# Two-layer graph network: the message loop of layer 1 without branches, with the sums of the last group ahead of the gather of the next

**Profile.** How to read it: one execution, slowest core, us unless ns; L and a number is a source line. 1 busy time by engine, 2 the same in 40 slices (tenths; PEclk the granted TensorE clock), 3 DMA queues, 4 the chain that set the end, 5 groups by cost and what they waited for, 6 DMA issues and landing times. The chain is left out here.

```text
span 11343.3 us, 231284 instructions
## 1 busy us (share of the span) xinstructions
PE 8317.6 (73%) x62880; PEld 6382.6 (56%) x62881; DVE 5921.7 (52%) x18169; ACT 2173.0 (19%) x7321; POOL 7694.9 (68%) x7653
## 2 busy tenths in 40 slices
PE   4777755666555565566566665999999999999999
PEld 3666633333333333333355554888888888888885
DVE  6999953333333333333399985444444444444443
ACT  0000011111111111111177751111111111111111
POOL 3666657777777777777755540777777777777771
PEclk9999965555555655655655555555555555555555
DMA  6500022232222222222244432333333333333331
GB/s 247 233 0 0 0 63 75 76 77 76 75 75 74 75 75 75 76 76 75 67 111 111 111 98 77 91 86 86 87 86 86 86 87 86 86 86 86 86 82 34
DMA packets 614478, 946.79 MB, mean 83 GB/s; under 512 B 191566, under 2 KB 368073, under 8 KB 614189
## 3 DMA queue, kind: packets, MB, share of 16 engines
q1 hardware_dynamic: 414442, 637.16, 19.2%
q0 software_dynamic: 200000, 309.20, 9.9%
HBM read 688.50 MB, written 257.25 MB: 83 GB/s over the span
## 5 line engine op out<-in xcount | busy, mean ns | idle before, releaser
L1209 POOL DMA_INDIRECT tables<-a_half,src_i x3125 | 3044.9, 974 | 1271.0 <-issue 948.5
L811 POOL DMA_INDIRECT moved<-tables,place x3125 | 3155.1, 1010 | 1021.2 <-issue 1019.9
L780 PE MATMUL ps_place<-place_hot,ones_bf 128*128 128x392 bf16 (+3 forms) x4996 | 1171.8, 384 | 1566.9 <-DVE place_hot L743 1566.7
L780 PEld LDWEIGHTS ps_place<-place_hot,ones_bf 128*128 128x128 bf16 x4996 | 554.1, 130 | 2235.3 <-DVE place_hot L743 1925.6
L1330 PE MATMUL ps_msum<-tables,src_cols 128*128 128x64 f32 x6250 | 1497.8, 427 | 0.0
L1330 PEld LDWEIGHTS ps_msum<-tables,src_cols 128*128 128x128 f32 x6250 | 1380.3, 329 | 136.7 <-issue 136.7
L1234 DVE TENSOR_TENSOR src_cols<-ps_pre,tables 128x640 f32<-128x640 f32 x625 | 515.2, 824 | 1699.8 <-DMA tables<-a_half,src_i 1697.3
L801 ACT ACTIVATE tables<-ps_rows,edge_cols 128x64 f32<-128x64 f32 x3125 | 709.9, 319 | 3379.0 <-DMA moved<-tables,place 3309.6
L550 POOL TENSOR_TENSOR tables<-hi_hot,edge_cols 128x490 f32<-128x490 bf16 x625 | 853.2, 1365 | 472.8 <-DVE hi_hot L559 472.8
L725 DVE CAST place<-place_f 128x5 int32<-128x5 f32 x625 | 109.3, 175 | 2022.2 <-DMA moved<-tables,place 2021.8
L1311 ACT ACTIVATE src_cols<-src_cols 128x640 f32<-128x640 f32 x625 | 460.4, 737 | 3486.6 <-DVE src_cols L1234 3486.6
(11 more groups left out here) (218 smaller groups left out, 11670.3 us busy)
## 6 DMA issues: line engine op xcount, KB each, us to landing
dst_rows<-in_dst SPq DMA_DIRECT2D x625, 320.0 KB, 3.5
tables<-moved SPq DMA_DIRECT2D x723, 162.5 KB, 2.2
moved<-sums SPq DMA_DIRECT2D x180, 650.0 KB, 11.0
m_dst_rows<-in_dst SPq DMA_DIRECT2D x625, 160.0 KB
moved<-tables,place POOLq DMA_INDIRECT x3125, 2.6
tables<-a_half,src_i POOLq DMA_INDIRECT x3125
b_rows<-b_half SPq DMA_DIRECT2D x625, 48.0 KB
attr_rows<-attr_parts SPq DMA_DIRECT2D x625, 11.2 KB
```

Source lines behind the costliest of these rows:

```text
L780: return pe.matmul(ps_place[:, j0:j1, :], stationary[:, :], hot, start=False, stop=False, skip_group_check=True)
L811: pool.indirect_dma_start(out=moved[:, :], out_offset=bass.IndirectOffsetOnAxis(ap=place[:, s, j:j + 1], axis=0), in_=rows[:, s, j, :], in ...
L1209: pool.indirect_dma_start(out=a_rows[:, s, j, :], out_offset=None, in_=a_dram[:, :], in_offset=bass.IndirectOffsetOnAxis(ap=src_i[:, s, j: ...
```

**Old kernel.**

| what | value |
|---|---|
| median of the runs | 11351.46 us |
| profiled execution, its own time | 11345.19 us |
| its span | 11343.3 us |
| message loop, from its first indirect DMA (7051.47) to its last DVE addition (11062.15 + 0.20) | 4010.9 us |
| first DVE pass of the loop's block over 128x3125 elements (src_f, at 7046.92) | 3.42 us |
| GpSimd's indirect DMA of the loop, at its quickest / median (8000 to 10000 us) | 940 / 944 ns |

**Computes.**

```python
# layer 0: degree-normalised sum of x over the edges, a 64x64 matrix, residual, layer norm
# layer 1, on its result x (12500 nodes, 400000 edges sorted by dst):
m = jnp.concatenate([x[src], x[dst], edge_attr], axis=-1)
m = jax.nn.relu(m @ W1.T + b1) @ W2.T + b2        # hidden width 128
aggr = jnp.zeros_like(x).at[dst].add(m)
# then a GRU cell of aggr and x, residual, layer norm
```

**Patch.**

- The branches for further blocks leave the loop. A second loop of its own (further_blocks) stands behind it, under one branch that is taken if any group has a further block. The gather no longer ends with a marking product (ps_mark); its last product raises the semaphore.
- node_hot for the five tiles is made by one comparison of the lanes with dst minus base, and a reduction over the five tiles (hot_sum) follows it. The counts are then one product with ones, not five. dst minus base is made once ahead of the loop, over 128x3125 elements.
- TensorE's loop is unrolled by 2 instead of 4 and does the sums of g-1 first, then the attribute's terms and the gather for g. It loads no bases. Loads of edge rows have two slots instead of four.

```diff
-            def body(g, s, use, blocks):
-                h = s % 2
+            def sum_group(g, h):
                 pe.wait_ge(node_hot_made, g + 1)
                 pe.wait_ge(relued, g + 1)
-                products(h).then_inc(summed, 1)
...
+                sum_at_nodes(pe, h).then_inc(summed, 1)
+
+            def body(g, h, use, _):
+
+                if not is_first(g):
+                    sum_group(g - 1, 1 - h)
 
                 wait(pe, added, g - 1)
-                pe.wait_ge(rows_in[s], use * 48 + 48)
...
-                extra_blocks(pe, blocks[s + 2], extra)
-
-                pe.matmul(ps_mark[:, 0:1], ones_bf[:, :], ones_bf[:, 0:1], start=True, stop=True).then_inc(gathered, 1)
-                if not is_first(g):
-                    sum_blocks(g - 1, 1 - h, blocks[s + 1])
-            over_groups(pe, NG, body, lambda g0, n: load_blocks(pe, rel_tab, regs, g0, n))
+                pe.wait_ge(rows_in[h], use * 48 + 48)
+                attribute_terms(pe, h, h)
+                pe.wait_ge(hot_made, g + 1)
+                gather_b(pe, h, h).then_inc(gathered, 1)
+            over_groups(pe, NG, body, slots=2)
+            sum_group(NG - 1, (NG - 1) % 2)
...
+        def sum_at_nodes(pe, h):
+            pe.matmul(ps_sum[0:1, h, C:2 * C], ones[:, 0:1], hot_sum[:, h, :], start=True, stop=True)
+            for j in range(G):
+                last = pe.matmul(ps_sum[:, h, 0:C], hidden[:, h, j, :], node_hot[:, h, j, :], start=(j == 0), stop=(j == G - 1))
+            return last
+
+        def make_node_hot(dve, h, rel):
+            return dve.tensor_tensor(node_hot[:, h, :, :], lane_row[:, 0:C].unsqueeze(1).to_broadcast([P, G, C]),
+                                     rel.unsqueeze(2).to_broadcast([P, G, C]), ALU.is_equal)
+
+        def make_hot_sum(dve, h):
+            return dve.tensor_reduce(hot_sum[:, h, :], node_hot[:, h, :, :].rearrange("p j c -> p c j"), AX_X, ALU.add)
...
+            def nodes_of(g, h):
+                make_node_hot(dve, h, cols(dst_rel, g * G, G)).then_inc(node_made, 1)
+                dve.wait_ge(node_made, g + 1)
+                make_hot_sum(dve, h).then_inc(node_hot_made, 1)
+
+            def pre(g, s, use):
                 dve.wait_ge(a_in[s], use * (16 * G) + 16 * G)
                 dve.wait_ge(gathered, g + 1)
 
                 wait(dve, summed, g - 1)
...
+                add_pre(dve, s, s % 2).then_inc(added, 1)
...
                 if not is_first(g):
-                    make_node_hot(g - 1, 1 - h, cols(base_col, g - 1, 1), node_hot_made)
-                    add_pre(*last_of(g, s, use))
+                    nodes_of(g - 1, 1 - h)
+                    pre(*last_of(g, s, use))
                     if not (isinstance(g, int) and g < 2):
-                        keep_first(g - 2, h, blocks[s])
-                    sum_extras(g - 1, blocks[s + 1])
+                        keep(g - 2, h, bases[s])
```

More of the change, by code:

```diff
@@ L190, in program @@
         counts_row = tables[0:1, 0:2 * NB_ROWS].bitcast(F32)
-        messages(nc, dst, attr9, lane_row, node_id, base_col, base_lane, block_col, ones_bf, ones, src_flat, src_hi, src_lo, weight, dst_f, c_parts, rel_tab, sums, counts_row, tables[:, 2 * NB_ROWS:], a_dram, b_dram)
+        messages(nc, dst, attr9, lane_row, base_col, base_lane, block_col, ones, src_flat, src_hi, src_lo, weight, dst_f, c_parts, rel_tab, sums, counts_row, tables[:, 2 * NB_ROWS:], a_dram, b_dram)
         update(nc, eps, x1_dram, x1T_dram, sums, counts_row, tables, src_flat, edge_cols[:, :, :].rearrange("p a b -> p (a b)"), W2_T, b2_row, Wih_x, Whh_x, out)
@@ L1122, in _, with load_bases, over_extra_blocks, messages @@
             sp.wait_ge(stored[1], 64 * (NU // 2))
[L1125 to L1150, removed]
+def load_bases(eng, rel_tab, regs, g0, count):
+    eng.load(regs[0:count], rel_tab[0:1, 1, bass.ds(g0 + 2, count)])
+    return [eng.snap(r).with_bounds(min_val=0, max_val=N - 1) for r in regs[0:count]]
+def over_extra_blocks(eng, rel_tab, regs, body):
+    eng.load(regs[0:1], rel_tab[0:1, 0, NG + 1:NG + 2])
+    last = eng.snap(regs[0]).with_bounds(min_val=0, max_val=(1 << 30) - 1)
+    total = eng.snap(eng.snap(last & 0x1FFFF) + (last >> 17))
+    with eng.If(total > 0):
+        with eng.Fori(0, NG) as g:
+            eng.load(regs[1:2], rel_tab[0:1, 0, bass.ds(g + 2, 1)])
+            eng.load(regs[2:3], rel_tab[0:1, 1, bass.ds(g + 2, 1)])
+            v = eng.snap(regs[1]).with_bounds(min_val=0, max_val=(1 << 30) - 1)
+            base = eng.snap(regs[2]).with_bounds(min_val=0, max_val=N - 1)
+            x0 = eng.snap(v & 0x1FFFF)
+            x1 = eng.snap(x0 + (v >> 17))
+            with eng.Fori(x0, x1) as x:
+                k = (x - x0 + 1).with_bounds(min_val=1, max_val=KB - 1)
+                body(g, x, k, (base + k * C).with_bounds(min_val=0, max_val=N - 1))
+def messages(nc, dst, attr9, lane_row, base_col, base_lane, block_col, ones, src_flat, src_hi, src_lo, src_f, dst_rel, c_parts, rel_tab, sums, counts_row, spare, a_dram, b_dram):
     with ExitStack() as ctx:
@@ L1157, in sem @@
             return ctx.enter_context(nc.semaphore(name))
[L1159 to L1162, removed]
+        dst_rows = sb("m_dst_rows", [C, 2, GE], I32)
+        attr_rows = sb("attr_rows", [9, 2, GE], BF16)
+        b_rows = sb("b_rows", [C, 2, 3 * HD], BF16)
+        hot_at = sb("hot_at", [P, 1], F32)
@@ L1168, in messages @@
+        dst_hot = spare[0:C, 2 * S * G * HD + 4 * G * C:2 * S * G * HD + 4 * G * C + 2 * GE].rearrange("p (a b) -> p a b", a=2)
         hidden = src_flat[:, 0:4 * G * HD].bitcast(F32).rearrange("p (a b c) -> p a b c", a=2, b=G)
         ps_pre = ctx.enter_context(nc.psum_tensor("ps_pre", [P, 2, 1024], F32))
-        ps_sum = ctx.enter_context(nc.psum_tensor("ps_msum", [P, 3, 512], F32))
-        ps_mark = ctx.enter_context(nc.psum_tensor("ps_mark", [P, 512], F32))
-        rows_in = [sem(f"edge_rows_in{s}") for s in range(S)]
+        ps_sum = ctx.enter_context(nc.psum_tensor("ps_msum", [P, 2, 512], F32))
@@ new lines, in attribute_terms, with gather_b @@
+        def attribute_terms(pe, slot, h):
+            for j in range(G):
+                pe.matmul(ps_pre[:, h, j * HD:(j + 1) * HD], attr_rows[:, slot, j * P:(j + 1) * P], c_parts[:, :],
+                          start=j in (0, 4), stop=False, skip_group_check=True)
+        def gather_b(pe, slot, h):
+            for j in range(G):
+                for i in range(3):
+                    last = pe.matmul(ps_pre[:, h, j * HD:(j + 1) * HD], dst_hot[:, h, j * P:(j + 1) * P],
+                                     b_rows[:, slot, i * HD:(i + 1) * HD], start=False, stop=False, skip_group_check=True)
+            return last
@@ new lines, in make_hot_sum, with add_pre, add_sums @@
+        def make_hot_sum(dve, h):
+            return dve.tensor_reduce(hot_sum[:, h, :], node_hot[:, h, :, :].rearrange("p j c -> p c j"), AX_X, ALU.add)
+        def add_pre(dve, s, h):
+            return dve.tensor_tensor(hidden[:, h, :, :], split3(ps_pre[:, h, 0:G * HD], G), a_rows[:, s, :, :], ALU.add)
+        def add_sums(dve, h, start):
+            here = cols(sums, start, C)
+            there = counts_row[:, bass.ds(start, C)]
+            dve.tensor_tensor(there, there, ps_sum[0:1, h, C:2 * C], ALU.add)
+            return dve.tensor_tensor(here, here, ps_sum[:, h, 0:C], ALU.add)
@@ new lines, in relu @@
+        def relu(act, h):
+            return act.activation(hidden[:, h, :, :], hidden[:, h, :, :], ACT.Relu)
+        every_group(nc, dst, attr9, base_lane, base_col, dst_rel, b_dram, a_dram, rel_tab, dst_rows, attr_rows, b_rows, dst_hot, src_i, a_rows, sums, counts_row, src_f, src_hi, src_lo,
+                    attribute_terms, gather_b, sum_at_nodes, make_node_hot, make_hot_sum, add_pre, add_sums, relu)
+        further_blocks(nc, dst, attr9, base_lane, block_col, dst_rel, b_dram, a_dram, rel_tab, dst_rows, attr_rows, b_rows, dst_hot, hot_at, rel_at, src_i, a_rows, src_f,
+                       attribute_terms, gather_b, sum_at_nodes, make_node_hot, make_hot_sum, add_pre, add_sums, relu)
@@ L1173, in messages, with every_group, sem @@
+def every_group(nc, dst, attr9, base_lane, base_col, dst_rel, b_dram, a_dram, rel_tab, dst_rows, attr_rows, b_rows, dst_hot, src_i, a_rows, sums, counts_row, src_f, src_hi, src_lo,
+                attribute_terms, gather_b, sum_at_nodes, make_node_hot, make_hot_sum, add_pre, add_sums, relu):
+    with ExitStack() as ctx:
+        def sem(name):
+            return ctx.enter_context(nc.semaphore(name))
+        rows_in = [sem(f"edge_rows_in{s}") for s in range(2)]
         a_in = [sem(f"a_rows_in{s}") for s in range(S)]
@@ L1185, in _, with body @@
         def _(sp):
-            regs = [sp.alloc_register(f"msg_sp{i}") for i in range(2 * (S + 2))]
-            def body(g, s, use, blocks):
[L1189 to L1200, removed]
+            regs = [sp.alloc_register(f"msg_sp{i}") for i in range(2)]
+            def body(g, h, use, bases):
```

(143 more changed lines are left out.)

21 lines of the change are left out of this document (8 added, 13 removed).

**Forecast.** GpSimd's DMAs paced the loop before (3993 us); the new order's closed chain, 6.87 us times 625, is 4294 us, so +301 us, plus some 7 us: about 11650 us, range 11500 to 11780.

**After the run.** Change in run time: +3.0%.

| | before | after |
|---|---|---|
| median | 11345.15 us (8 runs) | 11688.56 us (8 runs, 11673.65 to 11707.39) |
| ratio | | 1.0303, 95% interval 1.0291 to 1.0314 |
| span of the profiled execution | 11343.3 us | 11673.5 us |
| from the first add_pre to the last | 7080.54 to 11056.58 | 7076.86 to 11385.81 |
| period of the message loop (the above / 624) | 6.372 us | 6.905 us |

The kernel became 3.0% slower, 343 us by the medians. The two profiled executions differ by 330.2 us. In them the loop's 624 periods take 333 us more (4309.0 against 3976.0 us), entering the loop 5.2 us more (from the first VectorE pass to the first add_pre 33.6 us before, 38.8 after) and leaving it 0.8 us more; what lies ahead of the loop, which the change does not touch, took 8.9 us less in the second (its first VectorE pass starts at 7038.03, before at 7046.92).

What follows compares the result with a forecast made beforehand.

Steps and rivals of the forecast that it cites:

- The sum of the chain: Message loop: add_pre, ReLU and hand-over, ones, sums, attribute's terms, gather and the step to the next add_pre, 6.87 us a group.
- The term for the ones: TensorE's product with ones in the loop: about 0.23 us a group, down from 1.15 us.
- that for the gather and hand-over: End of the loop's chain: gather 1.78 us, then about 0.15 us to the next add_pre.
- TensorE's lighter work: Four fifths of the products with ones and the marking product leave the loop: some 1 us less a group, buying little alone.
- VectorE's new operations disturbed GpSimd's DMAs less: GpSimd's indirect DMAs in the loop fall at most from 974 to 944 ns, 94 us in all.
- a full clock for TensorE: Idle TensorE granted 2.4 GHz: its 5.1 us in the chain become about 2.6, time about 11300 us; chance of faster 0.12.
- The small terms: Pass over 128x3125 elements (3.4 us) and the second block's entry (4 us): some 7 us more.

**Why the prediction was right, and where its reason was incomplete.**

**The main cause.** With the sums of group g-1 ahead of the gather of group g (the new order; with the gather first it is the old), TensorE's gather, VectorE's add_pre, ScalarE's ReLU and TensorE's sums form a closed chain of 6.9 us a group, longer than the 6.37 us at which GpSimd's indirect DMAs paced the loop before. The period rose from 6.372 to 6.905 us, and 624 periods make 333 of the 343 us lost. Moving the sums ahead in the kernel before, and nothing else, cost 923 us (12240.66 against 11317.86 us, one run each; the five products with ones then lie in the chain as well). Five more products of 128 columns ahead of each gather cost 344 to 370 us in the new order (one run) and nothing measurable in the old (ratio 1.0259 against 1.0253).

**The forecast of the time.** It was 11650 us, between 11500 and 11780; measured were 11688.56 us. The sum of the chain was 6.87 us a group; in the trace it is 6.88 us, and the average period is 6.905. The loop was to lose 301 us and lost 333: 15 us of the difference are the chain's (4309.0 against 4294 us), 17 us come of taking GpSimd's 3993 us for the loop of before, where from the first add_pre to the last it is 3976.0. The chain's sum could be taken from the timeline of before, since the order changes which durations follow each other and hardly the durations. The term for the ones was put too low (0.23 us, measured 0.31), that for the gather and hand-over too high (1.93, measured 1.87).

**What the change removes.** The prediction said that TensorE's lighter work would by itself buy little, GpSimd being the pace. TensorE went from 94% to 73% busy in the loop, and no kernel with the gather first became faster than the one before. In the new order the lighter work does count, since it lies in the chain: the period is 6.905 us with it and 7.87 us with the order changed alone.

**What failed: the effect on GpSimd.** The prediction granted up to 94 us if VectorE's new operations disturbed GpSimd's DMAs less, and named GpSimd's pace, with less disturbance, as what would return were the chain not there. Where GpSimd sets the pace the opposite is true. With the old order and the rest of the change kept, the kernel still took 11659.42 us (ratio 1.0253), because the DMAs averaged 1066 ns instead of 974, 286 us in all. The single comparison over 320 elements is what makes them longer: with five operations of 64 elements in its place the ratio fell to 1.0071; leaving out the reduction changed nothing (1.0249). The last 0.7% of that kernel, 80 us, go with 79 us more of GpSimd's DMAs than in the kernel before: 26 us are two long DMAs at the start of the loop, 53 us come of more DMAs meeting VectorE's pass for dst_hot, 592 over 1 us against 419 before.

The two limits, 6.9 us of chain and 6.8 us of GpSimd, do not add up, since the longer one hides the other. While the order is new, the comparison costs nothing (1.0298 without it, 1.0303 with it). That also holds for the way out that the prediction named, a full clock for TensorE: the chain would have shortened, but by this the time would have stopped near 11660 us and not at 11300 (an estimate from the run with the old order; the full clock was never granted in the loop). The clock stayed at half in the whole loop, at 73% busy as at 94%.

**The false trail.** The longest wait in the profile after, VectorE's for the rows of b_half (813 us in 2000), was new and fitted the halved slots of the edge rows. Giving back four slots for the edge rows removed it and left the ratio at 1.0304; the same time was then waited for the gather. In that run GpSimd, too, had no idle time left (6.90 us a group), so it shows that the slots alone were no brake, and not what they would give to a kernel without the long DMAs.

**The small terms.** The further VectorE pass ahead of the loop and the entry of the second block of code were put at 7 us; entry and exit of the loop cost 5.2 + 0.8 = 6.0 us more.

**What to carry to other kernels.**

In a software pipeline write out, for each order of an engine's work, the circle of waits that leads back to the same instruction, with start-to-start times from the trace; if it is longer than the present pace, it becomes the pace, however idle each engine is. To see whether an engine's work is in that circle, add some of it: the same five products cost their full time in one order and nothing in the other. When undoing a step does not bring the time back, look for a second limit close behind before giving up the first; crossing the two changes, four kernels in all, shows both.

**What the runs showed of the hardware that was not expected.**

**Some of VectorE's passes hold GpSimd's indirect DMAs.** A DMA normally takes 0.94 us on GpSimd. With the order put back, one started at 9013.61 while VectorE compared for dst_hot (9013.44 to 9013.97), the comparison for node_hot followed without a gap to 9014.37, and the DMA ended at 9015.20, 0.83 us after it; so it took 1.59 us. It is as if nearly the whole DMA began anew once VectorE let go. Later operations, the reduction of 0.70 us or add_pre from PSUM, did not hold it: in the changed kernel's loop 403 DMAs began within a reduction and 538 within an add_pre, and none of them took over 1 us. A DMA that started just ahead of a dst_hot pass was not held either (in the changed kernel one at 9007.27 with the pass at 9007.27 took 0.94 us).

The pass for dst_hot holds by itself, and did so in the kernel before: of 444 DMAs that began within it, 407 took over 1 us, and they ended 0.82 us after the pass. The single comparison holds by itself too. The last group of the run with the old order has no dst_hot pass (L1192 is the comparison, L1196 the reduction, L1251 GpSimd's DMA):

```profile
11357.29 0.49 DVE L1192 TENSOR_TENSOR tables<-lane_row,edge_cols 128x320 f32<-128x320 bf16 x1
11357.48 1.13 POOL L1251 DMA_INDIRECT tables<-a_half,src_i  x1 [0.30 <-issue]
11357.82 0.69 DVE L1196 TENSOR_REDUCE hot_sum<-tables 128x64 f32<-128x320 f32 x1
```

In the changed kernel 85 DMAs began as the comparison began, while the last hundredths of dst_hot still ran; all 85 were held, to 0.82 us after the comparison. With the five short operations in the new order 38 began so and none was held. With five short operations behind dst_hot the DMAs were held only to about the end of dst_hot (1.32 us in the trace for one that started at 9008.84, dst_hot ending at 9009.26).

The Trainium skill, page "GPSIMD Engine Reference", section "Key points", says that GpSimd shares its SBUF interfaces with VectorE, in contention with VectorE instructions in a 2-port perf mode or with two SBUF inputs. The traces agree as far as they go: the comparison for node_hot has two inputs in SBUF and holds (1.13 us where it is alone), the reduction has one and does not. The pass for dst_hot has one as well and holds (1.20 us at 8027.48 in the kernel before); in which mode it ran, no trace shows. The page "SBUF — State Buffer" of the Trainium skill, section "SBUF: two separate sides", says of VectorE's passes in a 2-port perf mode that they lock GpSimd out, so that it cannot write the descriptors of its DMAs; that a DMA's time on GpSimd stretches would fit this, but no run here shows the descriptors.

**Phase decides how often.** The single comparison in place of five short operations cost 66 ns a DMA when GpSimd paced the loop (1066 against 1000 ns), and 18 ns in the new order (976 against 958 ns). Counted from the first add_pre to the last:

| kernel | DMAs over 1 us | their mean |
|---|---|---|
| before | 419 | 1.17 us |
| changed | 200 | 1.32 us |
| order put back | 623 | 1.52 us |
| order put back, five short operations | 592 | 1.19 us |
| new order, four slots | 621 | 1.61 us |
| kernel before with the new order | 0 | |

With the order put back, add_pre waits for the landing of a DMA, and VectorE's passes follow it at a fixed distance, upon the start of the next DMA, in nearly every group. The order of TensorE is not what decides: with four slots dst_hot no longer waits for its rows and follows add_pre at once, and in the new order as well nearly every group has a held DMA.

**A long hold at the start.** In all runs with the changed start of the loop whose traces have records of it (eight of nine), one DMA took 25 us across both clearing passes of VectorE; this is the changed kernel's timeline (L1251 is GpSimd's DMA, L1281 and L1282 are the clearing passes):

```profile
7042.58 3.06 POOL L1251 DMA_INDIRECT tables<-a_half,src_i  x1 [312.89 <-ACT src_i L1315]
...
7047.21 25.00 POOL L1251 DMA_INDIRECT tables<-a_half,src_i  x1 [0.31 <-issue]
7047.34 10.56 DVE L1281 MEMSET tables<- 1x12608 f32 x1 [2.56 <-issue]
7060.48 10.56 DVE L1282 MEMSET sums<- 128x12608 f32 x1 [2.58 <-issue]
```

Before the change the same two passes ran beside DMAs of 0.94 us. It costs little here, as the loop waits for VectorE anyway. Where GpSimd sets the pace, as with the order put back, it counts: only 6 DMAs are done ahead of the first add_pre, in the kernel before 20. The DMA of 3.06 us began within the new pass over 128x3125 elements (7041.36 to 7044.77) and ended 0.87 us after it; why the clearing passes hold a DMA only after the change stays open.
